# Where VectorE's routing steps stand within the attention beats of a fused conv, attention and mixture-of-experts kernel

## The edit

Of the routing steps at the end of a VectorE beat, the index searches (`order`) and the scans move up within their beat, to right behind the copy of the turned weights. The ranks stay at the end of their beat. The places move to behind the copy of the next beat, and the labels to the end of that next beat. No operation is added or removed.

```diff
                     copy_pt(t)
+                    g = group_at(t, ORDER)
+                    if g is not None:
+                        order(g, 0, tiles(g))
+                    g = group_at(t, PLACE)
+                    if g is not None:
+                        scans(g)
+                    g = group_at(t - 1, PLACE)
+                    if g is not None:
+                        places(g)
                     h = turned_at(t)
                     if h is not None:
                         fetch(h)
...
                         scale(t - 1)
                     g = group_at(t, PLACE)
                     if g is not None:
-                        scans(g)
                         ranks(g)
-                        places(g)
+                    g = group_at(t - 1, PLACE)
+                    if g is not None:
                         labels(g)
                     g = group_at(t, CHOOSE)
                     if g is not None:
...
                     g = group_at(t, ORDER)
                     if g is not None:
-                        order(g, 0, tiles(g))
                         mark(g)
```

## The program it belongs to

```python
x = x + conv(_gn(x))                       # deformable convolution, not touched here
t = _to_tokens(x)
t = t + attention(_ln_t(t))                # 8 heads, window of 65 keys, two layer norms, one linear layer
t = t + ffn(_ln_t(t))

def ffn(x):                                # 8192 tokens, D = 128, 8 experts, hidden size 512
    logits = xt @ Wr + br
    probs = softmax(logits, axis=-1)
    top_p, top_idx = top_k(probs, 2)
    weights = top_p / top_p.sum(axis=-1, keepdims=True)
    xe = normalised(xt)[None] * ln_g[:, None, :] + ln_b[:, None, :]
    h = gelu(einsum('end,edh->enh', xe, W1) + b1[:, None, :])
    y = einsum('enh,ehd->end', h, W2) + b2[:, None, :]
    return (weights[:, :, None] * y_of_the_two_experts).sum(axis=1)
```

## Where the time went without the edit

| what | value |
|---|---|
| median of 3 runs | 1392.82 us (1392.15 to 1398.63) |
| profiled execution, its own time | 1390.53 us |
| its span in the profile | 1388.7 us |
| TensorE matmul busy | 1156.5 us (83%) |
| VectorE busy | 972.8 us (70%) |
| ScalarE busy | 758.8 us (55%) |
| GpSimd busy | 698.1 us (50%) |
| mean granted clock of TensorE | 0.94 |

### Its profile

How to read it: one execution, slowest core, us unless ns; L and a number is a source line. 1 busy time by engine, 2 the same in 40 slices (tenths; PEclk the granted TensorE clock), 3 DMA queues, 4 the chain that set the end, 5 groups by cost and what they waited for, 6 DMA issues and landing times. The chain is left out here.

```text
span 1388.7 us, 40535 instructions
## 1 busy us (share of the span) xinstructions
PE 1156.5 (83%) x13526; PEld 778.7 (56%) x13526; DVE 972.8 (70%) x2314; ACT 758.8 (55%) x1979; POOL 698.1 (50%) x701
## 2 busy tenths in 40 slices
PE   3983398999989899799988888897789989799992
PEld 1552144444444444466655555565578979699881
DVE  4996889888898974567778777777746665355552
ACT  1221555455554532578857776675565756476660
POOL 3000287787877784012155656545337676554440
PEclk9997599999999999999999999999889999999995
DMA  3000100000000001411112112122312222234544
GB/s 133 0 0 17 33 1 1 0 0 0 0 0 0 0 0 36 129 39 39 33 42 61 48 36 56 41 64 55 101 38 72 69 75 76 78 86 130 138 123 144
DMA packets 69671, 69.32 MB, mean 50 GB/s; under 512 B 13791, under 2 KB 58719, under 8 KB 69111
## 3 DMA queue, kind: packets, MB, share of 16 engines
q1 hardware_dynamic: 59927, 47.33, 13.0%
q0 software_dynamic: 8704, 18.11, 3.9%
q10 hardware_dynamic: 864, 1.57, 0.3%
HBM read 31.49 MB, written 24.61 MB: 40 GB/s over the span
## 5 line engine op out<-in xcount | busy, mean ns | idle before, releaser
L2082 ACT ACTIVATE XA<-a_ps,e_b 128x128 f32<-128x128 f32 x576 | 164.5, 368 | 123.3 <-PE a_ps L1709 120.5
L1488 POOL DMA_INDIRECT picks<-XA x144 | 140.0, 972 | 153.5 <-ACT XA L2076 128.6
L1924 ACT ACTIVATE a_E<-a_E,a_nm 128x96 f32<-128x96 f32 x512 | 148.8, 364 | 89.6 <-DVE a_nm L2199 89.4
L477 POOL TENSOR_TENSOR s_pc<-s_wide,VP 128x512 f32<-128x512 f32 x112 | 143.0, 1277 | 61.1 <-ACT s_wide L556 55.1
L1719 PE MATMUL a_pt<-e_shared,XA 128*128 x1152 | 159.2, 282 | 13.1 <-ACT XA L2082 9.1
L1709 PE MATMUL a_ps<-XA 128*128 128x128 f32 x1152 | 158.4, 282 | 3.2 <-DVE XA L2441 2.4
L710 PE MATMUL s_pbc<-s_AT,s_sel 120*128 120x512 bf16 x400 | 134.2, 386 | 31.4 <-ACT s_wide L556 16.7
L468 POOL TENSOR_TENSOR s_acc<-s_acc,s_pb 128x512 f32<-128x512 f32 x112 | 142.2, 1270 | 21.9 <-DVE s_pb L639 20.7
L1719 PEld LDWEIGHTS a_pt<-e_shared,XA 128*128 128x128 f32 x1152 | 143.9, 196 | 16.5 <-issue 15.7
L721 PE MATMUL s_pout<-s_pa,s_opT 128*128 128x512 f32 x288 | 151.6, 608 | 0.0
L1709 PEld LDWEIGHTS a_ps<-XA 128*128 128x128 f32 x1152 | 144.5, 197 | 8.4 <-issue 7.9
(11 more groups left out here) (300 smaller groups left out, 2394.2 us busy)
## 6 DMA issues: line engine op xcount, KB each, us to landing
a_V<-a_VT SPq DMA_DIRECT2D x176, 68.0 KB
XA<-slots SPq DMA_DIRECT2D x144, 66.0 KB
a_Q<-picks SPq DMA_DIRECT2D x10, 512.0 KB, 4.4
X<-in_x SPq DMA_DIRECT2D x8, 512.0 KB, 8.1
c_y<-picks SPq DMA_DIRECT2D x6, 512.0 KB
out<-XA SPq DMA_DIRECT2D x10, 256.0 KB
picks<-XA POOLq DMA_INDIRECT x144, 2.4
slots<-in_c_pad SPq DMA_DIRECT2D x32, 66.0 KB
```

Of the source, the lines that this page charges most:

```text
L477: nc.gpsimd.tensor_tensor(prod_c[k][:].rearrange("p (a b) -> p a b", a=HALF), wide[k][:].rearrange("p (a b) -> p a b", a=HALF), window(n, ...
L1488: nc.gpsimd.indirect_dma_start(out=picks[ph], out_offset=bass.IndirectOffsetOnAxis(ap=block_rows[j][:, P:P + 1].bitcast(U32), axis=0), in_ ...
L1924: act.activation(E[t % 2][:, o, :], E[t % 2][:, o, :], ACT.Exp, bias=nm[:, t % 2, o:o + 1]).then_inc(powered, 1)
L2082: ins = act.activation(hT[j % 2][:, q * P:(q + 1) * P], p_h[j % 2][:, q * P:(q + 1) * P], ACT.Gelu, bias=ew.b1[:, bass.ds(e, 1), q:q + 1]. ...
```

## Timing with the edit

New time over old: 0.9955, so close to no change.

The kernel with the change takes 1386.8 us (median of 20 runs, 1378.17 to 1395.92) against 1392.25 us before (20 runs beside them): a ratio of 0.9955 with a 95% interval of 0.9937 to 0.9974. That is 5.5 us or 0.45% faster, clear of noise, inside the stated range and 2.3 us above the stated time. By its size it counts as the same rather than faster, and the prediction had given faster the higher chance (0.53 against 0.40).

A forecast was written before the change was run, and what follows sets the result against it. VectorE's routing between one beat's division and the next's scores was taken as the path: 3.8 us a group leave, GpSimd takes part back, 1.5 stay; five groups 7.5, sixth search about 1: 1384.5 us, range 1376 to 1393.

The forecast's parts named there:

- the ends of VectorE's beats lay on the path: Between beats: TensorE's matmuls wait about 30 us for biased scores over five groups, so a shorter beat end counts.
- the labels' delay would use up GpSimd's slack ahead of l_z: On GpSimd: labels end at 721 to 723 instead of 718.7, l_z at 732 to 734; 3.98 us were idle.
- The size of the index search's step: End of the index-search beat on VectorE: the searches, 698.39 to 699.60, leave it, 1.2 us.
- What of the index search is kept: Index-search beat: only about 0.5 us of slack ahead of l_xs, so some 0.7 of 1.2 us counted.
- The placing beat in the whole change: End of the placing beat on VectorE: scans of 0.9 us and about 1.7 us until the labels leave it.
- the beat behind the placing beat gets shorter: Beat after placing: if not shorter, labels end near 724.5, l_z near 735.4, 1.8 us a group, about 1402 us.
- What the index search of the sixth group adds: Sixth group's index search: a gain of about 1 us on top of the five groups' 7.5.

The follow-up runs named there:

- both of GpSimd's moves: The change, with GpSimd's payload operations one beat later and its later shares of sends two beats later, against the kernel before: 1363.12 us, ratio 0.9787.

## Looking back

### Why the prediction held in its sum, and which of its steps failed

The main cause of the measured outcome, only 5.5 us from routing steps that stood at the ends of VectorE's beats, is GpSimd's fixed order of work: a beat that VectorE no longer ends is ended by GpSimd. With the later shares of GpSimd's sends moved two beats back, the same division on VectorE made the kernel 20 us faster (1386.63 to 1366.32 us); with the sends in place 5.5 us (1392.25 to 1386.8). Moving the sends in the kernel before gave 5.7 us (1392.34 to 1386.63), so this order had a price there too, but a smaller one.

Two results of GpSimd matter: l_xs, which TensorE's linear layer needs in the placing beat, and l_z, which VectorE needs two beats after the labels. A group of tokens passes through eight beats, numbered 0 to 7; the index search is in beat 1, the counts in 2, the placing in 3. Lengths of beats are means over the five groups of one profiled execution; single starts and rows are from the group at 690 to 740 us.

- **That the ends of VectorE's beats lay on the path: right.** With the placing steps alone divided, the placing beat went from 9.77 to 7.15 us. The prediction had taken 0.9 us of scans and 1.7 us of places and labels off its end, 2.6 us in all.
- **That the labels' delay would use up GpSimd's slack ahead of l_z: right in its sizes, in that group.** The labels were forecast to end at 721 to 723 and l_z to stand at 732 to 734; on the clock of the trace before, the tick that follows the labels stands at 722.24 (718.74 before) and l_z at 733.15 (733.60 before). Of the 3.98 us of idle ahead of l_z nothing is left, and VectorE waits 8.5 us for l_z over the beats, 0.2 before. Beats 5 to 7 became 3.4 us longer. With the later sends moved back, beats 6 and 7 fell to 6.14 and 6.93 us, below what they took before (6.31 and 7.40). That the labels came at the forecast time is in part luck: the placing beat of this group began 4.2 us earlier than before, not the forecast 0.7, and grew by 2.0 us instead of losing 2.6.
- **The size of the index search's step: wrong.** It was put at the 1.2 us of the searches themselves. The search beat became 2.7 us shorter (9.09 to 6.41), because the marks behind the searches also start earlier and no longer meet GpSimd's l_z: the cast took 0.16 us instead of 1.25 and the two one-hots 0.36 instead of 1.37. The prediction's sum left the marks out, as if they kept their length, but most of that was waiting.
- **What of the index search is kept: by the trace wrong.** About 0.7 us a group was to stay, reckoned as 1.2 us less 0.5 us of slack ahead of l_xs. That sum has the slack the wrong way round: slack is what can be kept, and the rest is lost; and the row with 0.48 us of idle belongs to the placing beat, not to the search beat. With the index search alone moved, the search beat lost 2.6 us and the placing beat gained 2.7, so nothing stayed in the two beats (18.94 us, 18.86 before). The linear layer of the placing beat needs l_xs, and l_xs stands behind 16 payload operations, which stand behind the l_z of the search beat; that l_z starts at 699.55 us in both traces, on the clock of before. With these 16 operations put behind l_xs, the placing beat fell from 10.10 to 7.45 us and the kernel to 1374.8 us. The time is less sharp: with the index search alone moved the kernel took 1389.29 us against 1391.35 beside it, with an interval from no gain to 0.37%, and the execution whose beats are given took 10 us more than that median.
- **The placing beat in the whole change: wrong.** The prediction let it shrink by 2.6 us and set l_xs's slack of 0.5 us against the index search only. In the whole change the earlier search and the shorter placing press on l_xs in the one beat: it took 10.10 us, 9.77 before.
- **That the beat behind the placing beat gets shorter: it did, for a reason the prediction did not give.** The forecast of 721 to 723 for the labels' end asked for it; without it the labels were to end near 724.5 and the time to rise. The beat went from 7.57 to 5.74 us. Before, TensorE stood idle 2.73 us at the end of the placing beat and then ran at a granted clock of 0.50, where two matmuls took 1.89 us instead of 1.12; the mean clock of that beat rose from 0.78 to 0.99, and TensorE's busy time in it fell from 6.35 to 5.03 us. The clock, a term that the prediction put at nothing, is thus part of the gain, and part of the loss where it now falls (from 1.00 to 0.91 in beat 3, where TensorE waits for l_xs, and to 0.87 in beat 7). No run changes the clock alone, so its share stays open.

That the sum came out near the mark is luck in part: beats 1 to 4 lost 4.7 us a group where 3.8 were to leave, and beats 5 to 7 took 3.4 back where about 2.3 were to be given back. 1.2 us a group were left, 1.5 had been forecast. What the index search of the sixth group adds, put at about 1 us, no run separates.

Moving the sends gave 20.5 us where 7 to 12 had been expected from the waits. The 40 beats are 16.1 us shorter in the trace, nearly all of it in beats 5 to 7 (23.87 us a group to 20.68). The two profiled spans differ by 17.8 us, and the remaining 2.7 is that the profiled execution of the change took less than its median. VectorE's waits for l_z went (8.5 us), TensorE's for l_xs fell from 14.4 to 7.3 us, and the granted clock in beat 7 rose from 0.87 to 0.98; how much each of these gave is not shown by any run.

### What to carry to other kernels

When work is taken off the end of a stage, ask of every other engine what its next result in that stage stands behind in program order: an engine that is 50% busy on the page can have no idle time at all ahead of the one operation that others need. Read its idle time ahead of that operation (here 3.98 us ahead of l_z, 0.48 ahead of l_xs) and set it against the sum of all that will press on it, the delay of its inputs and the earlier need together. And a step that releases a long chain on another engine, as the labels do with 16 sends, is not free to move later even where the engine that makes it has the room. A wait of TensorE can also cost more than its own length, when the granted clock behind it is lower (here 1.89 us for two matmuls instead of 1.12): read the matmuls just behind the wait, and not the wait alone.

### What the runs showed of the hardware

In these traces small copies and casts of VectorE wait out whole elementwise operations of GpSimd. The cast of 128x16 elements took 0.16 us alone; begun at 699.60, just behind GpSimd's l_z (699.55 for 1.26 us), it took 1.25 us and ended at 700.85, 0.04 us after l_z. A copy of 128x32 in the scans, 0.18 us before, took 2.46 us and ended at 714.01, again 0.04 us after the last of three GpSimd operations back to back (711.29 for 0.47 us, 711.72 for 1.26, 712.94 for 1.03). In the kernel with both of GpSimd's moves the cast did the same through two of them, 2.35 us, when l_z came late. The Trainium skill, "SBUF — State Buffer", section "Who interferes with whom", says that a VectorE instruction in a mode that uses both of its port pairs, which copies and casts can enter, contends with GpSimd for the pair that the two share, and that the one which comes second "fully blocks" for the other's whole instruction. These traces agree in the length of the wait, though they do not show the mode, and they show a copy held through more than one instruction in a row.

So a tiny step on VectorE has a price that depends on where it falls: moving the scans gave them this collision in four of five groups (one long copy in each; 178 ns on the mean of the 10 copies before, 1107 after) at the same time as the earlier marks escaped theirs (cast 902 ns on the mean before, 169 after). In the placing beat the collision cost nothing that the trace shows, as TensorE was waiting for l_xs at the same time; with the index search alone moved there was no collision, and the placing beat was longer still (12.45 us). The rows, over the beats, first before, then after (busy us, mean ns):

```profile
L2311 DVE CAST m_fidx<-m_idx 128x16 f32<-128x16 uint32 x6 | 5.4, 902 | 0.2
L2336 DVE COPY m_scan<-m_scan 128x16 f32<-128x16 f32 (+1 forms) x10 | 1.8, 178 | 0.3
```

```profile
L2336 DVE COPY m_scan<-m_scan 128x16 f32<-128x16 f32 (+1 forms) x10 | 11.1, 1107 | 0.3
L2311 DVE CAST m_fidx<-m_idx 128x16 f32<-128x16 uint32 x6 | 1.0, 169 | 0.0
```

TensorE's clock did not fall behind every wait of some 2.7 us. In one placing beat (707 to 719 us) TensorE waited 2.80 us for l_xs with the change, and from 714 to 716 us its granted clock was 0.50; with the later sends moved back as well it waited 2.59 us in the same beat, and the two matmuls behind the wait took 1.12 us, as at full clock.
